# Four-layer transformer with two expert layers: one-instruction semaphore clear, fills on ScalarE's queue, five count products, weights ahead of rows

**Trace summary.** The page is one execution under the profiler, slowest core; times in us unless marked ns, Lnnn a source line. Parts: engine busy times, 40 slices in busy tenths (PEclk is TensorE's granted clock), DMA queues, the critical chain, the costliest instruction groups (busy, mean ns, idle before and its releaser), DMA issues. The chain is left out here.

```text
span 3357.6 us, 53815 instructions
## 1 busy us (share of the span) xinstructions
PE 2734.4 (81%) x19496; PEld 2117.8 (63%) x19496; DVE 2228.7 (66%) x4199; ACT 1853.3 (55%) x4363; POOL 1544.6 (46%) x1473
## 2 busy tenths in 40 slices
PE   1998699869986998596888878888788887788857
PEld 0465546554655575495777766777677776677756
DVE  2167416842683268433999959999599995999943
ACT  0364436543554455422887718877287773877723
POOL 0141214221422241313886618767088761886614
PEclk8999899989998999898999989999799998999988
DMA  9400000000000000093000000000000000000005
GB/s 221 132 1 1 5 10 1 1 5 10 1 1 5 10 1 1 21 332 104 4 7 1 1 5 4 7 1 1 5 4 7 1 1 5 4 7 1 1 19 162
DMA packets 75396, 93.46 MB, mean 28 GB/s; under 512 B 9324, under 2 KB 61339, under 8 KB 74984
## 3 DMA queue, kind: packets, MB, share of 16 engines
q1 hardware_dynamic: 61278, 70.70, 7.5%
q0 software_dynamic: 5184, 10.29, 0.9%
q10 hardware_dynamic: 8650, 8.77, 0.8%
HBM read 61.58 MB, written 28.62 MB: 27 GB/s over the span
## 5 line engine op out<-in xcount | busy, mean ns | idle before, releaser
L1662 POOL TENSOR_TENSOR arena<-arena 128x1536 f32<-128x1536 f32 (+9 forms) x480 | 1024.5, 2161 | 337.0 <-DVE arena L1726 250.1
L1530 PE MATMUL psum<-ident,arena 128*128 128x128 f32 (+7 forms) x7168 | 869.0, 279 | 221.7 <-ACT arena L1631 204.0
L1530 PEld LDWEIGHTS psum<-ident,arena 128*128 128x128 f32 (+7 forms) x7168 | 792.2, 137 | 328.4 <-ACT arena L1631 260.6
L1621 ACT ACTIVATE arena<-arena 128x64 f32<-128x64 f32 (+7 forms) x2048 | 707.7, 484 | 144.1 <-PE psum L1539 144.1
L1726 DVE TENSOR_TENSOR arena<-arena,psum 128x1536 f32<-128x1536 f32 (+9 forms) x480 | 494.3, 1062 | 78.2 <-ACT arena L1631 70.5
L1712 DVE TENSOR_TENSOR arena<-arena,psum 128x1536 f32<-128x1536 f32 (+9 forms) x480 | 493.6, 1061 | 22.6 <-POOL arena L1662 20.7
L894 POOL TENSOR_SCALAR arena<-arena 128x512 f32<-128x512 f32 (+3 forms) x512 | 264.1, 533 | 498.7 <-DVE arena L857 498.6
L1631 ACT ACTIVATE arena<-arena 128x1536 f32<-128x1536 f32 (+2 forms) x288 | 405.7, 1415 | 148.9 <-DVE arena L1712 148.9
L815 ACT ACTIVATE arena<-arena 128x512 f32<-128x512 f32 (+3 forms) x512 | 281.7, 552 | 183.5 <-DVE arena L850 183.5
L517 POOL TENSOR_SCALAR veps<-mv 128x1 f32<-128x1 f32 x112 | 21.5, 192 | 707.7 <-DVE mv L512 703.0
L768 PEld LDWEIGHTS psum<-ident,arena 128*128 128x128 f32 x1280 | 142.1, 144 | 169.5 <-ACT arena L826 83.6
(11 more groups left out here) (265 smaller groups left out, 3796.7 us busy)
## 6 DMA issues: line engine op xcount, KB each, us to landing
arena<-in_L_ffn_W SPq DMA_DIRECT2D x39, 768.0 KB
arena<-in_L_ffn_W SPq DMA_DIRECT2D x23, 514.0 KB
rows_d<-xrow SPq DMA_DIRECT2D x1, 9504.0 KB, 51.0
y_d<-xrow SPq DMA_DIRECT2D x1, 9216.0 KB, 80.5
arena<-rows_d SPq DMA_DIRECT2D x62, 66.0 KB, 3.9
y_d<-arena POOLq DMA_DIRECT2D x39, 64.0 KB, 4.8
arena<-in_L_ffn_h_w ACTq DMA_DIRECT2D x2, 1024.0 KB
wa<-in_L_attn_W_attn ACTq DMA_DIRECT2D x1, 1536.0 KB
```

Of the source, the lines that this page charges most:

```text
L1530: last = nc.tensor.matmul(ps[ch.half][0:rows, to:to + P], buf[:, c:c + rows], ident[:], start=first, stop=False, is_transpose=True, skip_g ...
L1621: nc.scalar.activation(by_key[:, 0:HD - r, j], keys[:, h, 0:HD - r], ACT.Exp, bias=NB[:, j:j + 1], scale=Q3[tt % 2][:, j:j + 1]).then_inc( ...
L1662: last = nc.gpsimd.tensor_tensor(of_piece(D3[n % 5], piece), q, keys_on(K3[tt % 2], k, nk, w), ALU.mult)
```

**Starting point.**

| what | value |
|---|---|
| median of 3 runs (lowest to highest) | 3361.55 us (3359.6 to 3368.39) |
| the profiled execution's own time | 3359.82 us |
| span of the profile | 3357.6 us |
| busy: TensorE matmul / VectorE / ScalarE / GpSimd | 81% / 66% / 55% / 46% |
| mean granted TensorE clock | 0.936 of full speed |
| start block, to the first instruction of the loop | 84.8 us |
| first expert stage, first to last load of SyncE | 1423.7 to 1530.1 us |
| last expert stage, first load of SyncE to the end | 3266.0 to 3357.6 us |

**Reference program.**

```python
def reference(...):                     # x: 4 x 512 x 128, float32, four layers
    x = L0_attn_x
    x = _layernorm(x + _L0_attn_ref(...))   # one head, 512 x 512 scores
    x = _layernorm(x + _L0_ffn_ref(...))    # gated, ternary weights, 512 hidden
    x = _layernorm(x + _L1_attn_ref(...))   # 16 heads of 64, 4 key heads, causal
    x = _layernorm(x + _L1_ffn_ref(...))    # bit-linear, squared relu
    x = _layernorm(x + _L2_attn_ref(...))   # 16 heads, causal, pruned keys
    x = _layernorm(x + _L2_ffn_ref(...))
    x = _layernorm(x + _L3_attn_ref(...))   # attention over the 64 channels of each head
    x = _layernorm(x + _L3_ffn_ref(...))
    return x

def _L2_ffn_ref(X, Wg, bg, W1, W2, W3):          # 8 experts, each token goes to 2
    logits = jnp.einsum('btd,de->bte', X, Wg) + bg
    topv, topi = jax.lax.top_k(logits, S)
    w = jax.nn.softmax(topv, axis=-1)
    xs = X[:, :, None, :] * w[..., None]
    out = X
    for e in range(E):
        h = jax.nn.silu(jnp.einsum('btsd,dh->btsh', xs, W1[e])) * jnp.einsum('btsd,dh->btsh', xs, W3[e])
        y = jnp.einsum('btsh,hd->btsd', h, W2[e])
        mask = (topi == e)[..., None]
        out = out + jnp.where(mask, y, 0.0).sum(axis=2)
    return out

def _L3_ffn_ref(x, router_W, router_b, W1, b1, W2, b2):   # 8 experts, each token goes to 1
    logits = jnp.einsum('bsd,de->bse', x.astype(jnp.float32), router_W) + router_b
    probs = jax.nn.softmax(logits, axis=-1)
    top1 = jnp.argmax(probs, axis=-1)
    mask = jax.nn.one_hot(top1, N_EXPERTS, dtype=x.dtype)
    gates = mask * probs.astype(x.dtype)
    h = jax.nn.relu(jnp.einsum('bsd,edf->besf', x, W1) + b1[:, None, :])
    y = jnp.einsum('besf,efd->besd', h, W2) + b2[:, None, :]
    return jnp.einsum('bse,besd->bsd', gates, y)
```

**Modification.**

- `clear()` names the semaphores as one range, in one instruction, in place of one instruction for each of them; both loops pass `hint_back_edge=True`.
- The two fills move from SyncE's queue to ScalarE's, behind its wait for all weights.
- `count_pe` multiplies the triangle with all four tiles and a zeroed fifth at once, and then adds the product of ones with tile k to all later columns: five products in place of 14.
- `blocks_sp` issues the weights of the first five blocks as soon as the table is there, and only then waits for the scatters and issues rows. The wait for the scatters, which stood ahead of the table's, comes behind the weights.
- `experts3_pool` issues the scatter of block t - 1 behind the two small operations of block t, where it stood behind those of its own block.

```diff
--- before.py
+++ after.py
@@ -193,7 +193,7 @@
         F1 = take(NT * NE)
         F2 = take(NT * NE)
         EX = take(NT * NE)
-        G = take(NT * NE)
+        G = take((NT + 1) * NE)
         CT = take(NT * NE)
         PL = take(PLACES)
         sm = take(8 * NT)
@@ -297,11 +297,6 @@
                         sp.dma_start(lat[:, 0:P], inp["L1_ffn_w_fc"][m * P:(m + 1) * P, :]).then_inc(quant_in, 16)
                     else:
                         sp.dma_start(lat, inp["L1_ffn_w_proj"]).then_inc(quant_in, 16)
-                sp.wait_ge(sort_in, 6)
-                sp.dma_start(rows_d.rearrange("(p k) n -> p k n", p=P),
-                             xrow[:, None, 0:ROW].to_broadcast([P, (NE + 1) * REGION // P, ROW])).then_inc(filled, 16)
-                sp.dma_start(y2_d.rearrange("(p k) n -> p k n", p=P),
-                             xrow[:, None, 0:P].to_broadcast([P, (NE + 1) * REGION // P, P])).then_inc(y2_filled, 16)
                 sp.wait_ge(xn_in, 16)
 
             @block.scalar
@@ -341,6 +336,11 @@
                 load(wg3[:], inp["L3_ffn_router_W"])
                 load(bg3[:], inp["L3_ffn_router_b"].partition_broadcast(P))
                 act.wait_ge(weights_in, n_w[0])
+                act.wait_ge(sort_in, 6)
+                act.dma_start(rows_d.rearrange("(p k) n -> p k n", p=P),
+                              xrow[:, None, 0:ROW].to_broadcast([P, (NE + 1) * REGION // P, ROW])).then_inc(filled, 16)
+                act.dma_start(y2_d.rearrange("(p k) n -> p k n", p=P),
+                              xrow[:, None, 0:P].to_broadcast([P, (NE + 1) * REGION // P, P])).then_inc(y2_filled, 16)
 
             @block.gpsimd
             def _(pool):
@@ -1104,19 +1104,17 @@
 
 
             pe.wait_ge(s["chosen"], 1)
-            for i in range(NT):
-                for k in range(i, -1, -1):
-                    nc.tensor.matmul(psO[:, i * NE:(i + 1) * NE], ustrict[:] if k == i else ones[:], G[:, k * NE:(k + 1) * NE],
-                                     start=k == i, stop=k == 0)
+            nc.tensor.matmul(psO[:, 0:(NT + 1) * NE], ustrict[:], G, start=True, stop=False)
             for k in range(NT):
-                last = nc.tensor.matmul(psO[:, NT * NE:(NT + 1) * NE], ones[:], G[:, k * NE:(k + 1) * NE],
-                                        start=k == 0, stop=k == NT - 1)
+                later = tiles(psO[:, (k + 1) * NE:(NT + 1) * NE], NE)
+                last = nc.tensor.matmul(later, ones[:], G[:, None, k * NE:(k + 1) * NE].to_broadcast([P, NT - k, NE]),
+                                        start=False, stop=k == NT - 1)
             last.then_inc(s["counted"], 1)
 
         def over_tiles(a):
             return a[:, :, None].to_broadcast([P, NT, NE])
 
-        l3, f13, f23, l23, ex3, g3, ct3 = (tiles(a, NE) for a in (L, F1, F2, L2, EX, G, CT))
+        l3, f13, f23, l23, ex3, ct3 = (tiles(a, NE) for a in (L, F1, F2, L2, EX, CT))
         m1, mm = sm[:, 0:NT], sm[:, NT:2 * NT]
         d_, w1_, w2_ = sm[:, 2 * NT:3 * NT], sm[:, 3 * NT:4 * NT], sm[:, 4 * NT:5 * NT]
         xrow3 = tiles(xrow[:], ROW)
@@ -1155,6 +1153,7 @@
         def route2_dve(dve):
             s = r2
             then = in_turn(dve, s["chain"])
+            nc.vector.memset(G[:, NT * NE:(NT + 1) * NE], 0.0)
             dve.wait_ge(s["logits"], 1)
             then(nc.vector.tensor_tensor(l3, tiles(psT[:, 0:NT * NE], NE), bg2[:, None, :].to_broadcast([P, NT, NE]), ALU.add))
             first_best(then, f13, l3)
@@ -1162,7 +1161,7 @@
             then(nc.vector.scalar_tensor_tensor(L2, F1, NEG, L, ALU.mult, ALU.add))
             first_best(then, f23, l23)
             nc.vector.tensor_tensor(d_, m1, w1_, ALU.subtract).then_inc(s["route"], 1)
-            nc.vector.tensor_tensor(G, F1, F2, ALU.add).then_inc(s["chosen"], 1)
+            nc.vector.tensor_tensor(G[:, 0:NT * NE], F1, F2, ALU.add).then_inc(s["chosen"], 1)
             dve.wait_ge(s["exp"], 1)
             then(nc.vector.tensor_scalar(w2_, d_, 1.0, None, ALU.add))
             then(nc.vector.reciprocal(w1_, w2_))
@@ -1194,7 +1194,7 @@
             then(nc.vector.reciprocal(w2_, w1_))
             then(nc.vector.tensor_tensor(ex3, ex3, over_tiles(w2_), ALU.mult))
             first_best(then, f13, ex3)
-            nc.vector.tensor_copy(G, F1).then_inc(s["chosen"], 1)
+            nc.vector.tensor_copy(G[:, 0:NT * NE], F1).then_inc(s["chosen"], 1)
             then(nc.vector.tensor_tensor(f23, f13, ex3, ALU.mult))
             then(nc.vector.tensor_reduce(xrow3[:, 0:NT, P], f23, AX.X, ALU.add))
             place_dve(dve, s, then, (f13,))
@@ -1261,19 +1261,30 @@
         def y_bank(t):
             return psum[:, 6 + t % 2, 0:P]
 
-        def blocks_sp(sp, s, blocks, weights, cols, bias, rows_free):
-            sp.wait_ge(s["table"], 1)
-            for t in range(blocks):
-                if t >= NXG:
-                    sp.wait_ge(rows_free, t - NXG + 1)
-                sp.dma_start(XG[t % NXG], rows_d[bass.ds(row_of(sp, t), P), :]).then_inc(s[f"xg{t % NXG}"], 16)
-                if t >= NWS:
-                    sp.wait_ge(s["down"], t - NWS + 1)
+        def blocks_sp(sp, s, blocks, weights, cols, bias, rows_free, sent):
+            def load_weights(t):
                 e = expert_of(sp, t)
                 sp.dma_start(WS[t % NWS][:, 0:cols], weights[bass.ds(e, 1)].rearrange("o p n -> p (o n)"))\
                     .then_inc(s[f"ws{t % NWS}"], 16)
                 if bias is not None:
                     sp.dma_start(B2[t % NWS][0:1, :], bias[bass.ds(e, 1)]).then_inc(s[f"ws{t % NWS}"], 16)
+
+            def load_rows(t):
+                sp.dma_start(XG[t % NXG], rows_d[bass.ds(row_of(sp, t), P), :]).then_inc(s[f"xg{t % NXG}"], 16)
+
+            sp.wait_ge(s["table"], 1)
+            for t in range(NWS):
+                load_weights(t)
+            sp.wait_ge(scattered, 16 * sent)
+            for t in range(NXG):
+                load_rows(t)
+            for t in range(blocks):
+                if t + NWS < blocks:
+                    sp.wait_ge(s["down"], t + 1)
+                    load_weights(t + NWS)
+                if t + NXG < blocks:
+                    sp.wait_ge(rows_free, t + 1)
+                    load_rows(t + NXG)
 
         def blocks_pe(pe, s, blocks, per_weight, ups, down_at, bias):
             def turn(t):
@@ -1415,17 +1426,21 @@
                     rows(t - 1)
 
         def experts3_pool(pool, s):
-            for t in range(BLOCKS_3):
-                i = t % NT
-                pool.wait_ge(s["aggr"], t + 1)
-                nc.gpsimd.tensor_scalar(veps[:, i:i + 1], mv[:, 2 * i + 1:2 * i + 2], EPS, 1.0, ALU.add, ALU.mult).then_inc(s["veps"], 1)
-                pool.wait_ge(s["veps"], t + 1)
-                nc.gpsimd.tensor_tensor(rstd[:, i:i + 1], veps[:, i:i + 1], mhalf[:, 0:1], ALU.pow).then_inc(s["rstd"], 1)
-                pool.wait_ge(s["rows"], t + 1)
-                nc.gpsimd.indirect_dma_start(out=out.rearrange("b t d -> (b t) d"),
-                                             out_offset=bass.IndirectOffsetOnAxis(ap=place_b[:, t % 3:t % 3 + 1], axis=0),
-                                             in_=YB[t % 3], in_offset=None, bounds_check=BATCH * T - 1, oob_is_err=False)\
-                    .then_inc(s[f"out{t % 3}"], 16)
+            for t in range(BLOCKS_3 + 1):
+                if t < BLOCKS_3:
+                    i = t % NT
+                    pool.wait_ge(s["aggr"], t + 1)
+                    nc.gpsimd.tensor_scalar(veps[:, i:i + 1], mv[:, 2 * i + 1:2 * i + 2], EPS, 1.0, ALU.add, ALU.mult)\
+                        .then_inc(s["veps"], 1)
+                    pool.wait_ge(s["veps"], t + 1)
+                    nc.gpsimd.tensor_tensor(rstd[:, i:i + 1], veps[:, i:i + 1], mhalf[:, 0:1], ALU.pow).then_inc(s["rstd"], 1)
+                if t > 0:
+                    j = (t - 1) % 3
+                    pool.wait_ge(s["rows"], t)
+                    nc.gpsimd.indirect_dma_start(out=out.rearrange("b t d -> (b t) d"),
+                                                 out_offset=bass.IndirectOffsetOnAxis(ap=place_b[:, j:j + 1], axis=0),
+                                                 in_=YB[j], in_offset=None, bounds_check=BATCH * T - 1, oob_is_err=False)\
+                        .then_inc(s[f"out{j}"], 16)
             for j in range(3):
                 pool.wait_ge(s[f"out{j}"], 16 * len(range(j, BLOCKS_3, 3)))
 
@@ -1784,14 +1799,14 @@
 
         ex = blocks_sems("ex")
         loop_sems = sems[first_loop_sem:]
+        assert [x.num - loop_sems[0].num for x in loop_sems] == list(range(len(loop_sems)))
 
         def clear():
-            for s_ in loop_sems:
-                nc.sync.sem_clear(s_)
+            nc.sync.sem_clear(range(loop_sems[0].num, loop_sems[-1].num + 1))
             nc.all_engine_barrier()
 
 
-        with nc.Fori(0, BATCH) as b:
+        with nc.Fori(0, BATCH, hint_back_edge=True) as b:
             with nc.Block() as block:
                 @block.sync
```

(6 more changed lines are left out.)

**Forecast.** TensorE was busy 81% of the span, but the change was priced where every engine stands still or waits on a short chain: 54 + 12 + 30 + 7 + 5 = 108 us, so 3254 us, range 3225 to 3290 us.

**Effect.** Faster: a run takes 3.5% less time than it did.

The changed kernel takes 3245.5 us (median of 4 runs, 3243.49 to 3253.43) against 3362.65 us for the kernel before: ratio 0.9651, 95% interval 0.9633 to 0.967. The profiled span fell from 3357.6 to 3239.3 us, by 118.3 us.

The account below looks back on a forecast made before the run.

Parts of the forecast that it names:

- clearing: At nine barriers, 128 semaphores cleared one by one: 6 us off each of nine gaps, 54 us.
- hint: At six back edges, ScalarE's turning back costs 2.9 us more than leaving; saving 2 us each gives 12 us.
- counts: VectorE's wait for the count products in both loops: five instead of 14 save 30 us over eight passes.
- start: Start block: fills issued behind the weights start about 7 us earlier, so 7 us go.
- last stage: Experts in the last stage: opened GpSimd ring, less a first block delayed by 4 us, net gain 5 us.
- first expert stage: Earlier expert stage, between the loops: rows queue behind weights, no change.
- the rival: Back edges of both loops: their gain belongs to SyncE's shorter program, so dropping the hint changes no gap; no chance given.
- the ring: Last stage: GpSimd's scatter issue, wait for VectorE's scaling and two small operations take 3.13 us per block; swapping opens it.
- the late first block: Last stage: five weight and bias loads of 1.8 us ahead of the first rows delay the first block by 4 us.

**Why the prediction was right, and which terms were mis-sized.**

The forecast was 3254 us (3225 to 3290), 108 us less than before; the kernel took 3245.5 us, 117 us less. The main cause of the gain is that clearing the semaphores one by one on SyncE kept all engines at a barrier nine times: 129 clears took 7.2 us or more of each gap, one clear of the whole range takes 0.24 us, and putting them back alone lengthened the nine gaps by 66 us.

The terms hold one by one: clearing and hint were to give 66 us and the nine gaps shrank by 76.6; counts 30 us and 29.3; start 7 us and 5.8; last stage 5 us and 7.9; first expert stage nothing, and it took 1.8 us more. That makes 117.8 of the 118.3 us by which the profiled span fell. What was sized too small was the gaps, by 10.6 us.

- **Clearing: right in mechanism, sized low.** The forecast took 6 us off each of nine gaps, 54 us, from a gap of 8.19 us of which it left 2 us for barriers. That gap shrank to 1.39 us, and the gaps that no back edge touches shrank by 6.8 to 7.2 us, which makes nine of them about 62 us. With the clears one by one again, and nothing else undone, all gaps grew by 7.3 to 7.6 us, 66 us in nine, and the kernel took 3318.6 us, 0.9873 (0.9846 to 0.99) of the kernel before. Part of the difference between 62 and 66 us is that a clear took 59 ns there and 56 ns in the kernel before (last gap). The term that was mis-sized is the 2 us left for barriers: at the exit of the second loop all that is left, barriers and the one clear, takes 1.4 us. The trace of the kernel before already had the walk, 7.2 us from its first clear to its last in that gap.
- **Hint: right.** It was to save 2 us at each of six back edges, 12 us, because turning back cost ScalarE 2.9 us more than leaving. That difference fell to 0.4 us, and with only the hint left out the back edges grew by 1.8 to 2.7 us, 13.6 us in all, while exits stayed. That the shorter list of clears had sped up the back edges was the rival, and this run excludes it. The Trainium skill says (Runtime: NRT & Kernel Launch, Instruction fetch mechanics) that a taken branch to a target outside the fetched pages stalls until they are fetched. The extra time at back edges alone, and its end with the hint, agree with that. So do the packets that fetch instructions: one of their two queues has 114 without the hint and 90 with it, and without it some come 1.5 to 2.5 us ahead of the first instruction of a pass, while all engines stand still.
- **Counts: right.** VectorE's wait for the counts fell from 5.98 to 2.15 us in a pass of the second loop and from 3.4 to 4.1 us to at most 0.3 us in one of the first, 29.3 us in eight passes where 30 us were forecast. With the 14 products alone put back the waits grew by 29.7 us. The ratio of five to 14 held although the new products have up to 40 columns instead of 8: 10 instructions take 2.3 us, 28 took 6.1 us. In the second loop both chains run at the lower level of TensorE's clock (granted 0.50), after 3.5 us in which it stood still. At the upper level the eight instructions of the router's product just before took 1.06 us together, so there the same edit would give about half (an estimate from these two rows).
- **Start: right, 1 us off.** The fills were to start 7 us earlier and open the first barrier 7 us earlier. They started 6.8 us earlier (32.45 us instead of 39.27), and the loop 5.8 us, because the second fill's issue lasted 44.99 us instead of 44.04. With the fills alone put back on SyncE they started 4.7 us later and the loop 5.8 us, as the issue lasted 46.04 us. The move has a price that stays hidden: the last quantized weight load, now in the middle of the fills, took 8.4 us from issue to its first use instead of 3.1 us, and TensorE's last product there ended 11 us later, still 12 us ahead of the barrier. The Trainium skill (DMA: Bandwidth & Descriptors, Issuing engines are not separate DMA queues) says that transfers issued by different engines interleave on the same 16 DMA engines; this load agrees, and so does the one before it, 7.7 us from issue to use instead of 1.8 us.
- **Last stage: right about the ring, wrong about the price of the late first block.** The forecast netted 5 us: a ring of 3.13 us per block opened, less 4 us because weights go out ahead of rows. The first product did come 4.4 us later (17.6 us behind the stage's first VectorE instruction instead of 13.2), but the stage gained 7.9 us. With the old order of loads alone the first block started at 13.1 us and the stage took 91.6 us, the same as 91.4. What ends it is SyncE, as far as waits tell: it issues a block's loads every 2.9 us, its last weight load goes out at 74.1 to 74.5 us in either order, and TensorE, which needs 2.5 us for a block, waits for rows. The subtraction of 4 us was the wrong step. Weights ahead of rows let SyncE start 3 us earlier, the late first block then made it wait 2.8 us for a weight buffer, and the sixth block's weights went out at 23.7 us, against 23.9 us with the old order. With the scatter alone put back in front of the next block's rstd the ring of 3.13 us came back and the stage took 101.6 us, at the upper level of the clock to its end; the reordering on GpSimd made the gain, and the weights ahead of rows added nothing to it.
- **First expert stage: no change forecast, 1.8 us more measured.** Rows that queue behind weights did delay TensorE's first instruction there, from 14.8 to 19.5 us into the stage. But with rows first again it came at 14.9 us and the stage still took longer, 147.5 us to its last gather instead of 145.8; so the order of loads is not what cost it. In five other kernels with this stage's code as changed it took 144.8 to 148.4 us, against 143.9 us in the one trace of the kernel before. A spread of 3.6 us for the same code leaves a cause for 1.8 us open.

A part no term had is TensorE's clock. The same work in the first loop kept TensorE busy 1125 us in the changed kernel and 1138 us both without the hint and with the fills back on SyncE. A pass was 2 to 3 us longer on average there, the four spent 113.0 and 110.8 us at the lower level instead of 84.7, and no other engine's busy time changed by more than 1.7 us. Outside its edited part each single profile of these two kernels was 17 to 18 us longer than the changed kernel's, and the one with the clears one by one 22 us; how much of that is clock was read only in the first loop for the two, and for the last only in its last stage, where TensorE fell to the lower level and 10 of the 22 us lie. What decides which passes run longer at the lower level was not settled: it showed already in a first pass, which the missing hint does not touch, and the kernel with the fills back on SyncE ran on a chip on which the kernel before took 3368.6 us.

**What to carry to other kernels.**

Price a barrier by the idle time of all engines across it in a place with nothing else under way, and look up how long the engine that works alone there takes: here 129 clears were 7.2 of 8.19 us, and the same list was paid at every pass. When a ring between two engines is opened, look for who takes over before subtracting costs at the start of the stage. Here the queue that issues the loads took over, and a first block 4.4 us later was free, because a later block's loads went out at the same time in either order. And read the effect of an edit in its own stretch: the span of a single profile differed here by up to 22 us outside the edited part.

**What the runs showed of the hardware that was not expected.**

- One semaphore clear costs 56 to 61 ns on SyncE (129 of them 7.2 to 7.8 us). A clear of all 129 as one range takes 0.24 us, and fits, with the barriers, in 1.4 us.
- The hint on the back edge is worth 1.8 to 2.7 us per turn here, in loops whose passes last 315 to 413 us. Without it the trace has instruction packets ahead of the first instruction of a pass.
- TensorE had the lower clock (granted 0.50) in the count's products of the second loop after standing still for 3.5 us: 28 instructions took 6.14 us, and eight of the same size just before took 1.06 us at the upper level.
- A fill of 9.2 MB from a broadcast source, issued behind another of 9.5 MB on the same queue, holds the issuing engine for 44 to 46 us, on SyncE (44.04 and 46.04 us) as on ScalarE (44.99 us).
- Two kernels that are the same program up to the first loop's end and entered the first loop at the same time (78.94 and 78.93 us) had its four passes the same to 0.1 us, lower clock included; another that differs from them only in the last stage and entered it at 78.14 us had them different by up to 1.3 us.
